# Pooled attention scaled in two places, and ScalarE's order around the convolution written out

### Which function is being tuned?

```python
h = _ln(x, ln_conv_g, ln_conv_b)
...
conv = jax.lax.conv_general_dilated(hc, conv_w, window_strides=(1,), padding='VALID', dimension_numbers=('NCH', 'OIH', 'NCH'), feature_group_count=G)
...
x = x + jnp.transpose(conv, (0, 2, 1))
h = _ln(x, ln_attn_g, ln_attn_b)
q = jnp.einsum('bsd,ed->bse', h, Wq) + bq
k = jnp.einsum('bsd,ed->bse', h, Wk) + bk
v = jnp.einsum('bsd,ed->bse', h, Wv) + bv
scale = jnp.arange(1, S + 1, dtype=x.dtype)[None, :, None]
pooled_q = jnp.cumsum(q, axis=1) / scale
pooled_k = jnp.cumsum(pooled_q * k, axis=1) / scale
x = x + pooled_k * v
```

### What was edited?

ScalarE's calls for two norms are written out in one list that interleaves them. TensorE's convolution of chunk 0 stands ahead of its second turn. GpSimd scales only the keys, in chunks of 512 columns, each after its key copy. VectorE's waits name the copy that a step reads. The second factor 1/(t+1) is applied as a per-token scalar (`invt`) where the turned result is added to X0: four instructions of 128 columns per chunk instead of one of 512.

```diff
-        for b in range(NB):
-            pool.wait_ge(qkv_taken, 6 * (b + 1))
-            for m in (KF, VF):
-                r = m[:, S * b:S * (b + 1)]
-                pool.tensor_tensor(r, r, invp[:], ALU.mult).then_inc(kv_scaled, 1)
+        for c in range(NC):
+            pool.wait_ge(qkv_taken, 3 * c + 2)
+            r = KF[:, C * c:C * (c + 1)]
+            pool.tensor_tensor(r, r, invp[:, C * (c % 2):C * (c % 2 + 1)], ALU.mult).then_inc(kv_scaled, 1)
...
-        for c in range(NC):
+        turn(2, 0, 0, lambda t: XS[:, t, :], 0)
+        conv(0)
+        for c in range(1, NC):
             turn(2, c, c, lambda t: XS[:, t, :], c)
-            if c:
+            if c >= 2:
                 conv(c - 1)
         conv(NC - 1)
...
-        norm_stage(
-                   lambda c: turned(2, c, c, ...),
-                   (EPS, eps55[:]), lambda c: weigh_rows(YG0, yg0_loaded, c), first_norm)
...
-        norm_stage(lambda c: turned(3, c, c, xt, ...), after=take_qkv)
+        weigh0(1)
+        dev2(0)
+        weigh0(2)
+        dev2(1)
+        weigh0(3)
+        turned2(0)
+        dev2(2)
+        first_norm(0)
+        turned2(1)
+        dev2(3)
+        first_norm(1)
+        first_norm(2)
+        turned2(2)
+        deviation(0)
+        first_norm(3)
+        turned2(3)
+        deviation(1)
+        turned3(0)
+        deviation(2)
+        turned3(1)
+        take_qkv(0)
+        deviation(3)
+        turned3(2)
+        take_qkv(1)
+        turned3(3)
+        take_qkv(2)
+        take_qkv(3)
...
+        chain(dve.tensor_scalar(invt[:], rowid[:, 0:QT, 0], 0.5, 1.0, ALU.mult, ALU.add))
+        dve.reciprocal(invt[:], invt[:])
...
         for b in range(NB):
             r = slice(S * b, S * (b + 1))
-            dve.wait_ge(qkv_taken, 6 * (b + 1))
+            dve.wait_ge(qkv_taken, 6 * b + 4)
             chain(dve.tensor_tensor_scan(TMP[:, r], onesS[:], QF[:, r], 0.0, ALU.mult, ALU.add))
-            dve.wait_ge(kv_scaled, 2 * b + 1)
+            dve.wait_ge(kv_scaled, 2 * b + 2)
             chain(dve.tensor_tensor(TMP[:, r], TMP[:, r], KF[:, r], ALU.mult))
             chain(dve.tensor_tensor_scan(QF[:, r], onesS[:], TMP[:, r], 0.0, ALU.mult, ALU.add))
-            dve.wait_ge(kv_scaled, 2 * b + 2)
+            dve.wait_ge(qkv_taken, 6 * b + 6)
             dve.tensor_tensor(QF[:, r], QF[:, r], VF[:, r], ALU.mult).then_inc(pool_done, 1)
-        norm(XS, X0, tok_ready, lambda c: add_chunk(X0, X0, 3 * NC + c, c, c))
+
+        def add_pooled(c):
+
+            dve.wait_ge(mo_ready, 3 * NC + c + 1)
+            for k in range(TPC):
+                t = TPC * c + k
+                ins = dve.scalar_tensor_tensor(X0[:, t, :], BK[c][:, P * k:P * (k + 1)], invt[:, t % QT:t % QT + 1],
+                                               X0[:, t, :], ALU.mult, ALU.add)
+            ins.then_inc(mo_taken, 1)
+            dve.wait_ge(mo_taken, 3 * NC + c + 1)
+
+        norm(XS, X0, tok_ready, add_pooled)
```

More of the change, by code:

```diff
@@ L223, in program @@
     tile_s = sb("tile_s", [P, T0], I32)
+    invt = sb("invt", [P, QT])
     HT = sb("HT", [P, NB, S + 3])
@@ L1276, in first_norm, with weigh0, dev2, turned2 @@
             ins.then_inc(x_normed, 1)
-        norm_stage(
-                   lambda c: turned(2, c, c, lambda c: HT[:, c // 2, 3 + C * (c % 2):3 + C * (c % 2 + 1)],
-                                    VC[:, R_GB + 0:R_GB + 1], VC[:, R_GB + 1:R_GB + 2]),
-                   (EPS, eps55[:]), lambda c: weigh_rows(YG0, yg0_loaded, c), first_norm)
+        def weigh0(c):
+            weigh_rows(YG0, yg0_loaded, c)
+        def dev2(c):
+            deviation(c, (EPS, eps55[:]))
+        def turned2(c):
+            turned(2, c, c, lambda c: HT[:, c // 2, 3 + C * (c % 2):3 + C * (c % 2 + 1)],
+                   VC[:, R_GB + 0:R_GB + 1], VC[:, R_GB + 1:R_GB + 2])
         def take_qkv(c):
@@ L1288, in take_qkv, with turned3 @@
                                bias=VC[:, R_BQKV + w:R_BQKV + w + 1]).then_inc(qkv_taken, 1)
-        norm_stage(lambda c: turned(3, c, c, xt, VC[:, R_GB + 2:R_GB + 3], VC[:, R_GB + 3:R_GB + 4]),
-                   after=take_qkv)
+        def turned3(c):
+            turned(3, c, c, xt, VC[:, R_GB + 2:R_GB + 3], VC[:, R_GB + 3:R_GB + 4])
+        weigh0(1)
[25 more added lines that the diff above has]
+        take_qkv(3)
         norm_stage(
```

### Where does the old version spend its time?

How to read it: one execution, slowest core, us unless ns; L and a number is a source line. 1 busy time by engine, 2 the same in 40 slices (tenths; PEclk the granted TensorE clock), 3 DMA queues, 4 the chain that set the end, 5 groups by cost and what they waited for, 6 DMA issues and landing times.

```text
span 1207.7 us, 22752 instructions
## 1 busy us (share of the span) xinstructions
PE 1020.4 (84%) x8232; PEld 436.4 (36%) x8233; DVE 913.9 (76%) x1420; ACT 783.3 (65%) x1563; POOL 210.8 (17%) x207
## 2 busy tenths in 40 slices
PE   6599989999999999999999975479997455868990
PEld 3222222222222222222222224346665433735660
DVE  5899989999999999999999957445554677463334
ACT  2269979999999999999999973134443543421333
POOL 7210000000000000000000002712222250073662
PEclk9679999999999999999999996589999686878995
DMA  3488950000000000000000009311110300011423
GB/s 120 144 222 213 160 88 15 8 8 15 15 10 6 14 15 12 4 15 15 15 1 2 2 8 319 108 33 34 37 32 22 104 3 0 1 38 50 122 80 105
DMA packets 76833, 66.85 MB, mean 55 GB/s; under 512 B 9386, under 2 KB 66111, under 8 KB 76743
## 3 DMA queue, kind: packets, MB, share of 16 engines
q1 hardware_dynamic: 70647, 53.91, 18.5%
q0 software_dynamic: 6096, 11.71, 3.2%
HBM read 34.93 MB, written 33.04 MB: 56 GB/s over the span
## 4 chain that ended last, share of the span: by engine, by line
PE 61%; DVE 11%; ACT 10%; issue 8%; POOL 4%; DMA 3%; SPq 2%; DVEq 0%; POOLq 0%; ACTq 0%
PE PVp L745 20%; PE ST L734 18%; ACT E L1129 8%; PE SM L872 6%; POOL xslots L585 3%; PE SM L1043 3%; PE SM L692 2%; DVE mx L1415 2%; PE ST L1053 2%; PE ST L719 2%; DVE XS L1496 1%; PE PVp L889 1%; DVE U L1654 1%; DVE stats L1481 1%; SPq L400 1%
## 5 line engine op out<-in xcount | busy, mean ns | idle before, releaser
L1415 DVE TENSOR_REDUCE mx<-SM 128x1 f32<-128x1024 f32 x512 | 592.0, 1218 | 43.2 <-PE SM L692 43.2
L1129 ACT ACTIVATE E<-ST 128x512 f32<-128x512 f32 x1024 | 553.0, 600 | 55.1 <-PE ST L734 43.3
L692 PE MATMUL SM<-KG,QG 64*128 64x512 bf16 x1024 | 332.0, 392 | 10.4 <-DVE mx L1415 4.2
L734 PE MATMUL ST<-Q,KG 64*128 64x512 bf16 x1024 | 325.0, 385 | 6.0 <-ACT E L1129 5.2
L745 PE MATMUL PVp<-E,Vw 128*32 128x256 f32 x4096 | 321.3, 391 | 0.4 <-ACT E L1129 0.4
L585 POOL DMA_INDIRECT xslots<-XI,idx x64 | 63.5, 993 | 760.7 <-DVE idx L1568 741.9
L745 PEld LDWEIGHTS PVp<-E,Vw 128*32 128x32 f32 x4096 | 84.4, 108 | 189.7 <-ACT E L1129 173.3
L734 PEld LDWEIGHTS ST<-Q,KG 64*128 64x128 bf16 x1024 | 67.9, 93 | 232.7 <-ACT E L1129 197.2
L692 PEld LDWEIGHTS SM<-KG,QG 64*128 64x128 bf16 x1024 | 65.3, 94 | 42.6 <-DVE mx L1415 37.8
L1650 DVE TENSOR_TENSOR A<-SM,B 128x512 f32<-128x512 f32 x39 | 27.0, 692 | 71.1 <-PE SM L872 71.0
L1235 ACT ACTIVATE A<-A 128x512 f32<-128x512 f32 x39 | 24.6, 632 | 77.8 <-DVE A L1650 77.8
(11 more groups left out here) (311 smaller groups left out, 1098.9 us busy)
## 6 DMA issues: line engine op xcount, KB each, us to landing
xslots<-XS SPq DMA_DIRECT2D x4, 2064.0 KB, 34.4
xslots<-XS SPq DMA_DIRECT2D x1, 3096.0 KB, 13.2
QG<-qrows SPq DMA_DIRECT2D x64, 48.0 KB
KG<-krows SPq DMA_DIRECT2D x64, 48.0 KB
XE<-xslots SPq DMA_DIRECT2D x39, 64.5 KB, 1.8
VF<-xslots SPq DMA_DIRECT2D x16, 129.0 KB, 2.4
orows<-XS POOLq DMA_DIRECT2D x4, 512.0 KB, 7.0
W1A<-in_W1a SPq DMA_DIRECT2D x8, 256.0 KB, 6.8
```

What stands on the lines that cost most here:

```text
L692: ins = pe.matmul(SM[n % 2][:, C * h:C * (h + 1)], QG[g % GB][r, P * qt:P * (qt + 1)], KG[g % GB][r, aa % 2, C * h:C * (h + 1)], start=Tru ...
L734: pe.matmul(bank[:], KG[g % GB][r, aa % 2, P * k:P * (k + 1)], Q2[p % 2][r, :], start=True, stop=True).then_inc(st_ready, 1)
L1129: act.activation(E[s % NE][:, aa, :], ST[n % 3][:], ACT.Exp).then_inc(st_taken, 1)
L1415: dve.reduce_max(mx[p % 2][:, m // 4, aa:aa + 1], SM[n % 2][:], AX).then_inc(sm_taken, 1)
```

### How long did it take before?

| | |
|---|---|
| time, median of 3 runs (lowest, highest) | 1210.54 us (1207.65, 1211.96) |
| the profiled execution's own time | 1209.51 us |
| its span | 1207.7 us |
| TensorE busy | 1020.4 us, 84% |
| VectorE busy | 913.9 us, 76% |
| ScalarE busy | 783.3 us, 65% |
| GpSimd busy | 210.8 us, 17% |
| granted TensorE clock, mean | 0.909 of full speed |

### Did it help?

The edit saved 0.61% of the run time.

The changed kernel takes 1202.22 us (median of 6 runs, 1199.32 to 1202.96); the kernel before takes 1209.56 us beside it (6 runs, 1207.47 to 1211.96). The ratio is 0.9939 with a 95% interval of 0.9918 to 0.9959: 0.6% faster, about 7.3 us, where 7.5 us were forecast.

What follows compares the result with a forecast made beforehand. The prediction took a TensorE-VectorE chain, from 981 us VectorE alone slowed by GpSimd, to set the end of the changed stretch. Its terms, -6.2 - 1.7 - 1.5 + 1.9 = -7.5 us, took 1210.5 to 1203 us, range 1199 to 1207.

Steps and rivals of the forecast that it cites:

- GpSimd's cost: Pooled attention, first batch's four VectorE steps: GpSimd's scaling costs 8.2 us; about 2 us stay, 6.2 us go.
- Narrower waits: VectorE's first sum no longer waits for the first batch's last two copies: about 1.7 us gained.
- The dearer add: Sum with X on VectorE's path: four products-with-sum (1.16 us) replace one 0.68 us add; four chunks cost 1.9 us more.
- The doubling named as a danger: Slower side, in the add: a product-with-sum reading PSUM costs twice 0.29 us, so adds cost 6.6 us more; slower 0.04.
- The earlier convolution and the order: TensorE, 960 to 972 us: convolution starts about 2 us sooner, but query projections gain only about 1.5 us.

Runs made afterwards that it cites:

- the pooled part: Kernel before with only keys scaled on GpSimd in chunks, narrower waits and second factor in the add; order and convolution as before: 1200.09 us, ratio 0.9946.
- the order alone: Changed kernel with the pooled attention of before put back, keeping ScalarE's written-out order and the earlier convolution: 1203.05 us, ratio 0.9983.

### Why was the prediction right in the time and where its terms were off?

The prediction said 1203 us and 1202.2 us were measured. The main cause is what it named: GpSimd's scaling of keys and values got out of VectorE's way. VectorE is what sets the end of the pooled attention; its four steps for the first batch fell from 15.3 to 10.0 us, 5.3 of the 7.9 us that the trace shows gained by the end of the stage (from VectorE's products-with-sum of the gathered expert rows to the addition of X0 to X). With only the pooled part of the change the kernel was 0.54% faster (ratio 0.9946, 0.9930 to 0.9963); with only the new order and the earlier convolution 0.17% (ratio 0.9983, 0.9966 to 1.0001, not clear of noise), and the 15.3 us were back.

Why GpSimd slows VectorE at all: four extra multiplications of 512 columns on GpSimd, whose result no engine waited for in that stage, stretched four VectorE steps from 7.04 to 10.82 us, while GpSimd's own four pieces took 10.86 us instead of about 5.1. Each VectorE row grew by 0.88 to 1.07 us, most of one GpSimd piece (1.27 us alone). The rows of the kernel before show the order of it:

```profile
985.30 2.34 POOL L630 TENSOR_TENSOR VF<-VF,invp 128x1024 f32<-128x1024 f32 x1
...
987.60 3.32 POOL L630 TENSOR_TENSOR KF<-KF,invp 128x1024 f32<-128x1024 f32 x1
988.76 4.31 DVE L1704 TENSOR_TENSOR_SCAN QF<-onesS,TMP 128x1024 f32<-128x1024 f32 x1
990.88 4.32 POOL L630 TENSOR_TENSOR VF<-VF,invp 128x1024 f32<-128x1024 f32 x1
993.10 3.18 DVE L1706 TENSOR_TENSOR QF<-QF,VF 128x1024 f32<-128x1024 f32 x1
```

The sum ends at 993.07, 2.15 us behind the end of the key multiplication (990.92); the value multiplication ends at 995.20, 2.13 us behind the sum; the product ends at 996.28, 1.08 us behind that. Alone the sum takes 2.29 us, the product 1.22, and the first value multiplication took 2.34. So each advances only when the other has ended: the two take turns by whole instructions. The Trainium skill says so on the page "SBUF — State Buffer", section "SBUF: two separate sides": VectorE and GpSimd have one port pair in common, taken as an exclusive lock for a whole instruction, and a VectorE operation with two SBUF inputs needs it when GpSimd reads SBUF. This case's traces agree: VectorE's sums and products with two inputs in SBUF grew by 0.88 to 1.07 us for each piece of 512 columns, and by 1.96 to 2.05 us for one of 1,024 columns.

Step by step:

- **GpSimd's cost, 8.2 us before, about 2 expected to stay (6.2 gone).** 3.0 us stayed, so 5.3 us went. The step was mis-sized by 0.9 us: the second key chunk met the first running sum and took 2.58 us, so that the product waited 1.16 us, and the third and fourth chunks each took a turn from VectorE (0.95 and 0.88 us). Leaving the values off GpSimd is the larger share: with keys alone scaled, but a batch at a time and after all copies, the four steps took 11.3 us, 4.0 us less than before.
- **Narrower waits (VectorE's first sum behind the fourth copy of the batch and not the sixth), 1.7 us expected.** 1.6 to 1.7 us, found twice: with the waits put back to all six copies, and with the pooled part of the change alone, each after setting off the length of the first convolution.
- **The dearer add, 1.9 us expected.** 1.75 us. The product-with-sum that reads PSUM took 1.12 us for four, as cheap as the SBUF one at 0.29 each. The doubling named as a danger did not come.
- **The earlier convolution and the order, 1.5 us expected.** This step failed as it was put: "the query projections gain only about 1.5 us". The first convolution started 2.5 us sooner (11.7 us into the stage and not 14.2) and the last one did end 1.5 us earlier, but the projections began 2.8 us earlier. Before, the first projection stood on TensorE behind the second chunk's turn, which waited until 973.77 us for VectorE, 2.1 us behind the last convolution's end. ScalarE's first square root of that norm stood behind its last row norming, 27.9 us into the stage (968.29 - 940.40); in the written-out order it stands 22.2 us into it (965.52 - 943.31). So the norm of both chunks was done beside the convolutions, and both turns followed at once. This is read from the rows below; no run changed ScalarE's list without the place of the convolution. The gain is not steady: with the order alone TensorE's clock rose later, the first convolution took 6.74 us instead of 5.26, and the sums began only 1.3 us earlier than before.

The rows of that last step, first of the kernel before (ScalarE's last two row normings merged, its square roots, TensorE's second turn), then of the changed kernel (the first of those square roots):

```profile
965.22 3.17 ACT L1274 ACTIVATE X<-X,shift,rstd 128x128 f32<-128x128 f32 x8
...
968.29 0.47 ACT L1175 ACTIVATE std<-mv,eps 128x4 f32<-128x4 f32 x2
...
973.77 0.66 PE L793 MATMUL SM<-ident,XS 128*128 128x128 f32 x4 [1.69 <-DVE XS L1496]
```

```profile
965.52 0.29 ACT L1177 ACTIVATE std<-mv,eps 128x4 f32<-128x4 f32 x1
```

Sum by the trace, to the end of the stage: -5.3 (steps), -4.4 (earlier first sum: 2.8 order, 1.6 waits), +1.75 (adds) = -7.9 us, beside the 7.3 us timed. Two misses offset each other in it: GpSimd's cost gave 0.9 us less than forecast, the order 1.3 us more.

That the timed 7.3 us agree so closely with 7.5 is therefore partly luck, and what lies outside the stage adds to it. From the start of the stage to the end of the kernel the profiled execution gained 10.2 us (1200.4 - 943.31 = 257.1 against 1207.7 - 940.40 = 267.3), and it had lost 2.9 us before the stage, in the attention, whose code did not change; in the other four traces, taken on another chip, the stage began anywhere from 933.85 to 941.10 us, so I don't put the 2.9 us down to the change. Behind the stage another 2.3 us were gained, 1.6 of them in 16 router matmuls that are the same in both kernels: over them the granted clock was 0.50 before and 1.00 after. In the timeline, before and after:

```profile
1043.77 3.60 PE L816 MATMUL ST<-rw,XT 128*128 128x16 f32 x16 [1.43 <-ACT XT L1154]
```

```profile
1037.76 1.96 PE L816 MATMUL ST<-rw,XT 128*128 128x16 f32 x16 [1.43 <-ACT XT L1156]
```

With the order alone these 16 took 1.96 us, with the pooled part alone 2.96, with the keys scaled a batch at a time behind all six copies 3.60, with the four extra multiplications on GpSimd 3.07. Whether the new order favours the quicker case (of the four traces with the new order two have 1.96 us, the others 3.07 and 3.60) stays open.

### What carries over to other kernels?

Where GpSimd and VectorE work on SBUF in the same stretch and VectorE sets the end, count GpSimd's instructions as VectorE time, for the kinds of VectorE operation that lose by it (here sums and products of two SBUF tensors, and the scaling named below): a row that is longer than its twin elsewhere in the trace is the sign, and no semaphore will show it. Move such work to where it rides on an instruction that must run anyway (here a factor that became the scalar of an add), and run what must stay on GpSimd early and in pieces, ahead of VectorE's own steps. When two traces are compared, count from a common event in front of the change, and look at the granted clock before a difference of one or two microseconds is put down to an order of instructions.

### What did the runs show of the hardware?

Not every VectorE operation loses time beside GpSimd. The timeline of the changed kernel, VectorE and GpSimd around 965 us:

```profile
958.66 1.11 DVE L1531 TENSOR_SCALAR XS<-X,mv,rstd 128x128 f32<-128x128 f32 x4
...
963.50 1.29 POOL L622 TENSOR_TENSOR X<-X,rows 128x512 f32<-128x512 f32 x1 [5.15 <-ACT X L1276]
...
963.98 0.88 DVE L1516 BATCH_NORM_STATS2 stats<-X 128x6 f32<-128x128 f32 x4
...
965.03 1.30 POOL L622 TENSOR_TENSOR X<-X,rows 128x512 f32<-128x512 f32 x1 [0.25 <-ACT X L1276]
...
965.50 0.69 DVE L1551 TENSOR_TENSOR X<-ST,X 128x512 f32<-128x512 f32 x1 [0.24 <-PE ST L925]
...
967.43 1.29 POOL L622 TENSOR_TENSOR X<-X,rows 128x512 f32<-128x512 f32 x1 [1.09 <-ACT X L1276]
...
967.62 1.96 DVE L1531 TENSOR_SCALAR XS<-X,mv,rstd 128x128 f32<-128x128 f32 x4
```

The statistics (0.88 us beside GpSimd, 0.87 alone) and the add with one input from PSUM (0.69 and 0.68) are untouched. The scaling from SBUF to SBUF with one tensor input is not: the row at 967.62 us took 1.96 us beside GpSimd's third add, where the same four took 1.11 us alone at 958.66; in all four traces with the new order this row takes 1.94 to 1.96 us.

The other surprise is the spread of the first convolution: 4.82, 5.20, 5.26, 5.45, 6.72 and 6.74 us in six traces, and in the four with the new order the TensorE work ahead of it is the same (5.20, 5.26, 6.72, 6.74). Those four lie up to 1.5 us apart, as much as the earlier end of the last convolution that the change brought.
